# Small VectorE operations between two halves of a row maximum, and the last batches of a norm moved to VectorE and into the next projection

## The edit

In attention VectorE takes the first half of the maxima, then divides by the softmax sum (`normalise`), adds the output product (`add_x`, one step later than before: S_AX), and in layer 2 does the norm's work, and only then the second half of the maxima and their split in two bf16 parts. The norm's steps all count one more. Of layer 2's last 12 batches (from LATE = 20 on) the norm is applied by VectorE in three operations, without ScalarE and GpSimd's three; the last four steps of it run inside the first four steps of layer 3's projection.

```diff
-        S_MT, S_S2, S_PV, S_NR, S_OT, S_Y = 1, 3, 4, 5, 6, 7
-        S_NS, S_NV, S_NX, S_NA = 8, 9, 10, 11
+        S_MT, S_S2, S_PV, S_NR, S_OT, S_Y, S_AX = 1, 3, 4, 5, 6, 7, 8
+        S_NS, S_NV, S_NX, S_NA = 9, 10, 11, 12
+        LATE = B - S_NA
+        N_END = B + S_AX
+        def norm_in_projection(l, st):
+            return Step(B, N_END + st.fixed - HEAD) if l.n == 2 and HEAD <= st.fixed < HEAD + S_NA - S_AX else None
...
# GpSimd: the root (with the two shift operations only for b < LATE), and the rest
+            def norm_apply(st):
+                if st.on(S_NA) and st.item(S_NA) < LATE:
...
+                    if norm_in_projection(l, st):
+                        norm_root(norm_in_projection(l, st))
                     ln_rstd(u, st)
...
-                    run_steps(pool, attend_pool, B, B + S_NA, B, 1, 0)
+                    run_steps(pool, attend_pool, B, N_END, B, 1, 0)
...
# ScalarE
-                    if l.n == 1 and st.on(S_NX):
+                    if l.n == 1 and st.on(S_NX) and st.item(S_NX) < LATE:
...
-                    run_steps(act, attend_act, B, B + S_NA, B, 1, 0)
+                    run_steps(act, attend_act, B, B + S_OT, B, 1, 0)
...
# VectorE
+            def norm_late(st):
+                if not st.on(S_NA) or st.item(S_NA) < LATE:
+                    return
+                b, r, j, i = st.item(S_NA), st.mod(S_NA, 2), st.mod(S_NA, GB), st.mod(S_NA, 2 * GB) // GB
+                if j == 0:
+                    dve.wait_ge(nri[i], 16 * (st.div(S_NA, 2 * GB) + 1))
+                dve.wait_ge(nrs, b + 1)
+                dve.wait_ge(xn, b)
+                dve.scalar_tensor_tensor(NT[:, r, :], X[:, b, :], NMV[:, j, 0:1], NROW[:, i, 0, j, :],
+                                         ALU.subtract, ALU.mult).then_inc(nsc, 1)
+                dve.wait_ge(nsc, b + 1)
+                dve.scalar_tensor_tensor(X[:, b, :], NT[:, r, :], NRSTD[:, j:j + 1], X[:, b, :],
+                                         ALU.mult, ALU.add).then_inc(nsh, 1)
+                dve.wait_ge(nsh, b + 1)
+                dve.tensor_tensor(X[:, b, :], X[:, b, :], NROW[:, i, 1, j, :], ALU.add).then_inc(xn, 1)
...
                 def project_dve(st):
+                    if norm_in_projection(l, st):
+                        norm_late(norm_in_projection(l, st))
+                        norm_stats(norm_in_projection(l, st))
                     ln_rows(u, st)
...
                     def add_x():
-                        if not st.on(S_Y):
+                        if not st.on(S_AX):
...
-                    for j in range(l.banks):
+                    for j in range(l.banks // 2):
                         max_bank(j)
-                    split_max()
                     normalise()
                     add_x()
                     if l.n == 1:
-                        norm_stats()
+                        norm_late(st)
+                        norm_stats(st)
+                    for j in range(l.banks // 2, l.banks):
+                        max_bank(j)
+                    split_max()
...
-                    run_steps(dve, attend_dve, B, B + S_NV, B, 1, 0)
+                    run_steps(dve, attend_dve, B, N_END, B, 1, 0)
                     continue
-                run_steps(dve, attend_dve, B, B + S_Y, 9, 8, 2)
+                run_steps(dve, attend_dve, B, B + S_AX, 9, 8, 2)
```

More of the change, by code:

```diff
@@ L776, in _, with norm_root @@
             pool.memset(VALL[:, :].rearrange("p (n c) -> p n c", c=9)[:, :, 8:9], 1.0).then_inc(ones_v, 1)
+            def norm_root(st):
+                if st.on(S_NV):
+                    b, j = st.item(S_NV), st.mod(S_NV, GB)
+                    pool.wait_ge(nag, b + 1)
+                    if b >= LATE + GB:
+                        pool.wait_ge(xn, b - GB + 1)
+                    elif b >= GB:
+                        pool.wait_ge(nxh, b - GB + 1)
+                    pool.tensor_tensor(NVE[:, j:j + 1], NMV[:, j, 1:2], eps[:, 0, 0:1], ALU.add).then_inc(nve, 1)
+                    if b < LATE:
+                        pool.tensor_tensor(NSHIFT[:, 0, j:j + 1], NMV[:, j, 0:1], minus_one[:, :],
+                                           ALU.mult).then_inc(nmn, 1)
+                    pool.wait_ge(nve, b + 1)
+                    pool.tensor_tensor(NRSTD[:, j:j + 1], NVE[:, j:j + 1], minus_half[:, 0:1],
+                                       ALU.pow).then_inc(nrs, 1)
+                    if b < LATE:
+                        pool.wait_ge(nmn, b + 1)
+                        pool.wait_ge(nrs, b + 1)
+                        pool.tensor_tensor(NSHIFT[:, 1, j:j + 1], NSHIFT[:, 0, j:j + 1], NRSTD[:, j:j + 1],
+                                           ALU.mult).then_inc(nms, 1)
+            def norm_apply(st):
+                if st.on(S_NA) and st.item(S_NA) < LATE:
+                    b, r, u = st.item(S_NA), st.mod(S_NA, 2), st.mod(S_NA, 2 * GB)
+                    if u % GB == 0:
+                        pool.wait_ge(nri[u // GB], 16 * (st.div(S_NA, 2 * GB) + 1))
+                    pool.wait_ge(nxh, b + 1)
+                    pool.tensor_tensor(NT[:, r, :], NT[:, r, :], NROW[:, u // GB, 0, u % GB, :],
+                                       ALU.mult).then_inc(nsc, 1)
+                    pool.wait_ge(nsc, b + 1)
+                    pool.tensor_tensor(NT[:, r, :], NT[:, r, :], NROW[:, u // GB, 1, u % GB, :],
+                                       ALU.add).then_inc(nsh, 1)
+                    pool.wait_ge(nsh, b + 1)
+                    pool.tensor_tensor(X[:, b, :], X[:, b, :], NT[:, r, :], ALU.add).then_inc(xn, 1)
             for l in LAYERS:
@@ L800, in _ @@
                         .then_inc(ones_v, 1)
-                run_steps(pool, project_pool, NG, NG + G_MAIN, 4, 2, 2, HEAD)
+                if l.n == 2:
+                    run_steps(pool, project_pool, NG, NG + G_MAIN, NG + G_MAIN, 2, 0, HEAD)
+                else:
+                    run_steps(pool, project_pool, NG, NG + G_MAIN, 4, 2, 2, HEAD)
                 if stop == "p1":
@@ L838, in attend_pool @@
                         pool.tensor_tensor(X[:, b, :], X[:, b, :], BROW[:, u // GB, u % GB, :], ALU.add).then_inc(xb, 1)
[L840 to L866, removed]
+                    if l.n == 1:
+                        norm_root(st)
+                        norm_apply(st)
                     if head_in_attention(st):
@@ L1390, in _, with norm_stats @@
                 return
+            def norm_stats(st):
+                if not st.on(S_NS):
+                    return
+                b, j = st.item(S_NS), st.mod(S_NS, GB)
+                dve.wait_ge(xadd, B + b + 1)
+                if st.past(S_NS + GB):
+                    dve.wait_ge(nve, b - GB + 1)
+                    if b < LATE + GB:
+                        dve.wait_ge(nmn, b - GB + 1)
+                dve.bn_stats(NSTATS[:, j, :], X[:, b, :]).then_inc(nst, 1)
+                dve.wait_ge(nst, b + 1)
+                dve.memset(after_stats[:, j % 2:j % 2 + 1], 0.0)
+                dve.bn_aggr(NMV[:, j, :], NSTATS[:, j, :]).then_inc(nag, 1)
+            def norm_late(st):
+                if not st.on(S_NA) or st.item(S_NA) < LATE:
+                    return
+                b, r, j, i = st.item(S_NA), st.mod(S_NA, 2), st.mod(S_NA, GB), st.mod(S_NA, 2 * GB) // GB
[10 more added lines that the diff above has]
+                dve.tensor_tensor(X[:, b, :], X[:, b, :], NROW[:, i, 1, j, :], ALU.add).then_inc(xn, 1)
             for l in LAYERS:
@@ L1415, in project_dve @@
                                              K3[:, r, 2, :], ALU.add, ALU.subtract).then_inc(spk1, 1)
-                run_steps(dve, project_dve, NG, NG + G_MAIN, 4, 2, 2, HEAD)
+                if l.n == 2:
+                    run_steps(dve, project_dve, NG, NG + G_MAIN, NG + G_MAIN, 2, 0, HEAD)
+                else:
+                    run_steps(dve, project_dve, NG, NG + G_MAIN, 4, 2, 2, HEAD)
                 if stop == "p1":
@@ L1461, in add_x @@
                     def add_x():
-                        if not st.on(S_Y):
+                        if not st.on(S_AX):
                             return
-                        b = st.item(S_Y)
+                        b = st.item(S_AX)
                         dve.wait_ge(yp, B * l.n + b + 1)
```

## The program it belongs to

```python
def L2(hidden, w, ...):                       # l2: 16 heads of 8 features
    h = sln(hidden, w)                        # norm over features, scaled and shifted per batch
    q, k, v = split(h @ Wqkv.T + bqkv)
    att = softmax(einsum('bhqd,bhkd->bhqk', q, k)) / D ** 0.5
    h1 = (att @ v) @ Wp.T + bp + hidden
    h2 = sln(h1, w)                           # gamma[b] * ((h1 - mu) / sqrt(var + eps) * g + b) + beta[b]
    return h2 + h1

def L3(x, c, ...):                            # l3: 8 heads of 16 features, then an MLP
    h = ln(x) * (1 + scale[b]) + shift[b]
    q, k, v = split(h @ in_proj_w.T + in_proj_b)
    ...
```

## Baseline

| | before |
|---|---|
| three timed runs, median (range) | 952.23 us (949.16 to 956.19) |
| the profiled execution, its own time | 952.12 us |
| its span in the trace | 950.4 us |
| mean granted TensorE clock | 0.919 of full speed |
| busy: TensorE, VectorE, ScalarE, GpSimd | 772.1, 646.3, 524.7, 487.8 us |
| costliest group: the row maxima (L1429), 320 of 685 ns | 208.0 us |
| idle just before the row maxima, nearly all until scores (L1799) | 84.5 us |

### Profiler output for the unedited kernel

How to read it: one execution, slowest core, us unless ns; L and a number is a source line. 1 busy time by engine, 2 the same in 40 slices (tenths; PEclk the granted TensorE clock), 3 DMA queues, 4 the chain that set the end, 5 groups by cost and what they waited for, 6 DMA issues and landing times.

```text
span 950.4 us, 25270 instructions
## 1 busy us (share of the span) xinstructions
PE 772.1 (81%) x8558; PEld 554.0 (58%) x8558; DVE 646.3 (68%) x1770; ACT 524.7 (55%) x1139; POOL 487.8 (51%) x857
## 2 busy tenths in 40 slices
PE   4998888987757999997998748787775848888997
PEld 1566666666435777765775426555553536655675
DVE  4678978878855877775336667888865757776520
ACT  2434444343743666666556646677664746665553
POOL 7556667556850222225347632666679833334443
PEclk9998979788986999999999958999996969999899
DMA  6811111000695466621322984667420985771224
GB/s 145 236 50 50 50 42 45 12 1 8 155 264 102 84 123 111 118 51 46 67 53 62 251 189 105 105 127 138 77 55 34 251 226 125 168 157 46 63 70 116
DMA packets 63129, 99.31 MB, mean 104 GB/s; under 512 B 10202, under 2 KB 44586, under 8 KB 58410
## 3 DMA queue, kind: packets, MB, share of 16 engines
q1 hardware_dynamic: 63018, 97.86, 45.1%
HBM read 75.68 MB, written 21.15 MB: 102 GB/s over the span
## 4 chain that ended last, share of the span: by engine, by line
PE 32%; issue 17%; DVE 15%; DMA 13%; POOL 11%; SPq 6%; ACT 5%; DVEq 0%; POOLq 0%; ACTq 0%
DVE M L1429 7%; DMA TKf<-parts_k_l 6%; PE P L1950 5%; PE P L1942 4%; PE P L1799 4%; PE P L1884 3%; PE P L1772 2%; PE P L1826 2%; DMA TQf<-MT 2%; SPq L508 2%; POOL KBLK L730 2%; PE P L1677 2%; DMA parts_q_l<-Q3f 2%; SPq L492 2%; POOL Q3f L740 2%
## 5 line engine op out<-in xcount | busy, mean ns | idle before, releaser
L1429 DVE TENSOR_REDUCE M<-P 128x4 f32<-128x512 f32 x320 | 208.0, 685 | 84.5 <-PE P L1799 82.4
L1077 ACT ACTIVATE PROB<-P 128x512 f32<-128x512 f32 x320 | 182.3, 594 | 56.5 <-PE P L1826 53.2
L822 POOL COPY HID<-VALL 128x144 f32<-128x144 f32 (+3 forms) x96 | 30.2, 316 | 241.3 <-PE P L1884 241.1
L1799 PE MATMUL P<-TKf,TQf 49*128 49x128 bf16 (+2 forms) x1280 | 81.2, 231 | 34.2 <-DVE M L1429 21.5
L1884 PE MATMUL P<-PROB,HID 128*32 128x128 f32 x2560 | 92.8, 283 | 0.0
L1799 PEld LDWEIGHTS P<-TKf,TQf 49*128 49x128 bf16 (+2 forms) x1280 | 56.0, 101 | 58.0 <-DVE M L1429 29.3
L1826 PE MATMUL P<-TQf,TKf 51*128 51x128 bf16 (+2 forms) x1280 | 78.9, 224 | 11.1 <-DMA TQf<-MT 8.2
L1950 PEld LDWEIGHTS P<-W,HID 128*128 128x128 f32 x512 | 64.6, 191 | 28.7 <-issue 17.1
L1237 DVE TENSOR_SCALAR XH<-X,MV,RSTD 128x128 f32<-128x128 f32 (+1 forms) x160 | 66.6, 478 | 19.2 <-POOL RSTD L711 19.1
L740 POOL TENSOR_TENSOR Q3f<-Q3f,NM 128x640 f32<-128x640 f32 x32 | 40.7, 1272 | 72.5 <-DVE NM L1324 72.5
L1151 ACT ACTIVATE HID<-P,C 128x512 f32<-128x512 f32 x64 | 44.0, 687 | 59.6 <-PE P L1942 59.6
(11 more groups left out here) (208 smaller groups left out, 1822.5 us busy)
## 6 DMA issues: line engine op xcount, KB each, us to landing
PROB<-gate_rows SPq DMA_DIRECT2D x32, 256.0 KB, 4.3
parts_q_l<-Q3f SPq DMA_DIRECT2D x32, 192.0 KB, 3.7
parts_k_l<-K3f SPq DMA_DIRECT2D x32, 192.0 KB, 3.7
TQf<-parts_q_l SPq DMA_DIRECT2D x32, 192.0 KB
TKf<-parts_k_l SPq DMA_DIRECT2D x32, 192.0 KB
XM<-gate_rows SPq DMA_DIRECT2D x24, 256.0 KB, 5.3
TQf<-parts_q_l SPq DMA_DIRECT2D x40, 128.0 KB
TKf<-parts_k_l SPq DMA_DIRECT2D x40, 128.0 KB
```

What stands on the lines that cost most here:

```text
L1077: act.activation(PROB[:, r, l.first[j]:l.first[j] + 4, :].rearrange("p h q -> p (h q)"), bank(2 + j % 2), ACT.Exp).then_inc(ex, 1)
L1429: dve.tensor_reduce(M[:, r, l.first[j]:l.first[j] + 4], bank(qk_bank(l, st, j)).rearrange("p (h k) -> p h k", h=4), AX.X, ALU.max, negate= ...
L1799: last = pe.matmul(bank(qk_bank(l, st, j), 128 * i, 128 * i + 128), TQ[lo:lo + l.extra, r, h % 8, tok], TK[lo:lo + l.extra, r, h % 8, tok] ...
```

## Timing with the edit

The kernel now needs 1.8% more time.

The changed kernel takes 969.1 us, the median of four runs (963.09 to 974.98), where the kernel before takes 951.84 us (949.16 to 956.19): 1.0182 times as long, with a 95% interval of 1.0132 to 1.0232. It is slower, by 1.3 to 2.3%. The profiled execution took 971.39 us, with a span of 969.6 us and a mean granted TensorE clock of 0.896 (0.919 before).

A forecast was written before the change was run, and what follows sets the result against it. VectorE was taken to set layer 2's attention step, TensorE layer 1, TensorE and loads layer 3. Terms -4 - 3.5 - 9 + 7 + 4 = -5.5 us gave 946.5 us, between 938 and 956.

The forecast's parts named there:

- The loss by the late load: Layer 2's norm rows, loaded in the step of use: three groups lose 7 us, VectorE's first late group about 4 us more.
- The slower case of the forecast: Rows land in 8.1 us at every wait and shorter steps only meet the loads: about 962 us; chance of slower 0.10.
- Layer 2's step: Layer 2's attention, set by VectorE: step falls from 4.50 to about 4.2 us, gaining 4 us (first 20 steps) and 3.5 us (last 12).
- The end of layer 2: VectorE idles 9.30 us before layer 3's first split, behind GpSimd's norm; taking that off GpSimd gains about 9 us net.
- Layers 1 and 3: Layer 1 is held by TensorE, layer 3 by TensorE and loads: nothing gained or lost there.

## Afterwards

### Why the prediction was wrong

The forecast was 946.5 us, within 1% of before, between 938 and 956 us: 16.5 us gained in and behind layer 2's attention, 11 us lost by a late load, nothing in layers 1 and 3. The time is 969.1 us, 17 us slower than before.

The main cause of the slower time is that the rows of layer 2's closing norm are loaded in the step that uses them. The change raised the lag of the norm's last step from 11 to 12, and an untouched line of the load queue goes by that lag and keeps to multiples of four, so that the load came four steps later and its use one. With the load alone moved back by four steps, the changed kernel took 953.66 us in place of 969.1 (1.0036 times the kernel before, in place of 1.0182), and no engine waited for these rows. With the lag alone raised in the old kernel, that one took 978.81 us in place of 951.24; that run also takes a step of slack from ScalarE, so its loss is not the late load's alone.

Two steps of the forecast failed. The loss by the late load was put at 11 us, and putting the load back was worth 15.4 us. The larger error is the gain: of the 16.5 us nothing is left in the total when the load is mended (1.0036, interval 0.9985 to 1.0086).

- **The loss by the late load** was named, and put at 7 us in three groups and 4 us at VectorE's first late group. The mechanism was right and the size too small. It was reckoned with a landing after 5.5 us each time, with ScalarE 2.3 us late at each of three waits. Measured, GpSimd could use the rows 9.4, 6.4 and 5.2 us after the issue, and ScalarE stood idle for 6.95, 4.16 and 1.60 us, 12.7 us in place of 7. The steps lost still more: three steps of layer 2 took 12.80, 9.28 and 6.57 us where the free ones take 4.06, 16.5 us more in all. VectorE's first late group waited 5.6 us. The slower case of the forecast, 962 us with a chance of 0.10, joined late landings with steps that only meet the loads; of both a part came true.
- **Layer 2's step**, put at 4.2 us, became 4.05 us: the mechanism was right. But the 7.5 us counted for it did not come. With the late load mended, layer 2's attention took 1.6 to 4.2 us less than before (137.4 to 140.0 us in four traces, 141.5 before). A part went into TensorE's waits for the loaded parts of k at the starts of groups: with the new order in layer 2 only they came to 7.5 us, against 3.0 us in the kernel before. Where the rest went is not shown.
- **The end of layer 2**, put at 9 us gained and 4 us lost to the first late group, gave 0.5 us (37.2 to 36.7 us from the last maxima to the projection), as VectorE's wait for the rows, 5.6 us, lay in it. With the load mended it gave 5.9 us, and 2.2 us of that went again within the projection, where a group with norm operations takes 6.5 us against 4.7: beside GpSimd those took 0.69, 1.20 and 1.12 us, 0.34, 0.35 and 0.29 us elsewhere. The 9 us were meant net of VectorE's added work there, but this slowing was not in them.
- **Layers 1 and 3** were put at nothing, as held by TensorE and loads. For layer 3 that failed. From the split of its projection's last group to the end, four traces with the new order there took 193.0 to 198.9 us and three with the old one 185.4 to 187.5 us. The sum into X came one step later, and TensorE's output product had to wait for it in the same step, which no output product did before: 15.9 us in all in the changed kernel, of which 3.7 us lie in layer 3's last steps, 2.6 us in layer 1's and the rest in layer 2's. With the old order put back in layers 1 and 3 and the load mended, the kernel took 944.49 us (0.9965 times the kernel before), against 953.66 with the new order everywhere. Whether the order or the later sum costs up to layer 3's last maxima is not shown. For layer 1 no loss is shown: up to its last maxima the traces do not differ by order.

So the step became shorter as forecast, but little of that reached layer 2's time, layer 3 gave it back, and the late load made the loss. Even the best kernel tried, 944.49 us, has an interval (0.9928 to 1.0001) that just reaches no gain at all. What the slower TensorE clock of the changed kernel's trace adds (a mean of 0.896 for 0.919) was not measured by itself; that best kernel had 0.906 in its trace and was not slower than before.

### What to carry to other kernels

When a pipeline's lag changes, look through every line that goes by that lag, the unchanged ones above all: a load that rounds its step to a group can jump by a whole group when the lag moves by one. Price a wait for a load by the longest landing that the trace has as well as by the median, and follow it through the in-order engines behind. And when an operation moves to a later step, look for whoever waited for it with one buffer, in every layer that shares the code, in the tails too. A step that becomes shorter is worth its gain times the number of steps only if nothing else, here the loads of the parts of k, sets the pace.

### What the runs showed of the hardware

A wait for a load on another engine reached TensorE's clock. From windows of the trace (first and last us, length; busy us of PE, PEld, DVE, ACT and POOL, granted clock, DMA share, GB/s), the changed kernel's stretch with the three waits, with 4 us ahead of the first of them and 4 us behind it:

```profile
640.00:703.00 63.00, 46.79 (x826) 33.84 (x824) 44.39 (x135) 37.80 (x91) 33.56 (x98) 0.86 0.48 85
...
641.00:645.00 4.00, 3.63 (x80) 2.66 (x72) 3.78 (x13) 3.18 (x9) 0.00 (x0) 1.00 0.99 155
...
652.00:656.00 4.00, 2.83 (x23) 2.09 (x23) 1.61 (x7) 2.39 (x7) 3.70 (x13) 0.50 0.01 2
```

And the stretch of the kernel before with about as many matmuls (829 for 826), in the same columns:

```profile
640.00:693.00 53.00, 41.41 (x829) 30.75 (x827) 43.99 (x134) 36.38 (x91) 34.74 (x102) 0.97 0.55 101
```

Over the stretch the granted clock was 0.86 in place of 0.97. TensorE ran at the higher of its two levels (1.2 and 2.4 GHz) from 641 to 645 us, then stood idle for 7.09 us until ScalarE went on, and ran at the lower one from 652 to 656 us: the product with v took 1.94 us behind that idle time, and 1.08 us ahead of it.

A load of 512 KB that landed 5.5 us after its issue as a rule took 9.3 us once, while loads of q and k parts were issued around it. And in layer 3's projection a VectorE operation of the norm that reads two tiles in SBUF took 1.20 us in place of 0.35 while GpSimd worked on other tiles.
